# Query-by-state products grouped, two PSUM banks swapped, logits moved in an attention and MLP kernel

## The diff under test

The four query-by-state products of a half leave `attend` and run in a row, in `earlier`: those of the first half behind the first state update, those of the second half behind blocks 0 and 1. The first half's bank is now Y and the second's X. The turn of `xm` stands behind block 7 instead of between blocks 5 and 6. The logits stand behind the first four MLP output blocks, their transposes behind the next four. ScalarE copies both halves before the transposed `xm`. VectorE's and GpSimd's programs stay as they are.

```diff
 # ScalarE
-   nc.scalar.activation(ot[u]..., (X, Y)[u][:, :], ACT.Copy)
+   nc.scalar.activation(ot[u]..., (Y, X)[u][:, :], ACT.Copy)
...
     if f:
         o_copy(0)
+        o_copy(1)
     if b:
         ...                         # x3t copy
     if f:
-        o_copy(1)
 # TensorE
+def earlier(k, u, b):
+    o = (Y, X)[u]
+    pe.wait_ge(s_["qt_done"], k + 1)
+    pe.wait_ge(s_["state"], 2 * (2 * k + u)) if late(k, 1) or u else pe.wait_ge(s_["pool_c"], 4)
+    if late(k, 1):
+        pe.wait_ge(s_["o_done"], 2 * k - 1 + u)
+    if u and b:
+        pe.wait_ge(s_["lny"], 14 * (k - 2) + 1)
+    for q in range(4):
+        g = q // 2
+        mm(o[:, q * P:(q + 1) * P], sx[u][:, g, 4 * (q % 2):4 * (q % 2) + 4, :].rearrange("p h n -> p (h n)"),
+           tile(qt, g, u), start=(q == 0), stop=False, skip_group_check=True)
...
-def attend(k, j, b):
+def attend(k, j):
     u, q = divmod(j, 4)
-    o = (X, Y)[u]
-    ...                             # the waits that earlier() has now
+    o = (Y, X)[u]
     pe.wait_ge(s_["masks"], 8 * k + j + 1)
-    g = q // 2
-    mm(o[:, q * P:(q + 1) * P], sx[u][...], tile(qt, g, u), start=True, stop=False, skip_group_check=True)
...
     update(k, 0, b)
+    earlier(k, 0, b)
...
     attend(k, 0)
     attend(k, 1)
+    earlier(k, 1, b)
     score(k, 2)
     attend(k, 2)
     attend(k, 3)
     update(k, 1, b)
     score(k, 3)
     attend(k, 4)
     attend(k, 5)
+    attend(k, 6)
+    attend(k, 7)
     if b:
         x3_turn()
-    attend(k, 6, b)
-    attend(k, 7, b)
...
 if f:
-    if b:
-        logits()
     otr(k, 0, m)
 if m:
     if f:
-        pe.wait_ge(s_["o_done"], 2 * k + 1)
+        pe.wait_ge(s_["o_done"], 2 * k + 2)
     w2_first(k, range(4 if f else 8))
+if f and b:
+    logits()
 if f:
     otr(k, 1, m)
-if f and b:
-    pe.wait_ge(s_["state"], 4 * k + 3)
-    logits_turn(k)
 if m:
     if f:
         w2_first(k, range(4, 8))
     else:
         w2_part(1, range(TAIL))
+if f and b:
+    pe.wait_ge(s_["state"], 4 * k + 3)
+    logits_turn(k)
```

More of the change, by code:

```diff
@@ L603, in o_copy @@
                         act.wait_ge(s_["pe_otr"], 2 * k)
-                    nc.scalar.activation(ot[u][:, :, :].rearrange("p a n -> p (a n)"), (X, Y)[u][:, :],
+                    nc.scalar.activation(ot[u][:, :, :].rearrange("p a n -> p (a n)"), (Y, X)[u][:, :],
                                          ACT.Copy).then_inc(s_["o_done"], 1)
@@ L1205, in score @@
                 ins.then_inc(s_["pe_sc"], 1)
-            def attend(k, j, b):
-                u, q = divmod(j, 4)
-                o = (X, Y)[u]
-                if q == 0:
-                    pe.wait_ge(s_["state"], 2 * (2 * k + u)) if late(k, 1) or u else pe.wait_ge(s_["pool_c"], 4)
-                    if u == 0:
-                        if b:
[L1215 to L1220, removed]
+            def earlier(k, u, b):
[11 more added lines that the diff above has]
+            def attend(k, j):
+                u, q = divmod(j, 4)
+                o = (Y, X)[u]
                 pe.wait_ge(s_["masks"], 8 * k + j + 1)
-                g = q // 2
-                mm(o[:, q * P:(q + 1) * P], sx[u][:, g, 4 * (q % 2):4 * (q % 2) + 4, :].rearrange("p h n -> p (h n)"),
-                   tile(qt, g, u), start=True, stop=False, skip_group_check=True)
                 for h in range(G):
@@ L1360, in step @@
                     score(k, 1)
-                    attend(k, 0, b)
-                    attend(k, 1, b)
+                    attend(k, 0)
+                    attend(k, 1)
+                    earlier(k, 1, b)
                     score(k, 2)
-                    attend(k, 2, b)
-                    attend(k, 3, b)
+                    attend(k, 2)
+                    attend(k, 3)
                     update(k, 1, b)
                     score(k, 3)
-                    attend(k, 4, b)
-                    attend(k, 5, b)
+                    attend(k, 4)
+                    attend(k, 5)
+                    attend(k, 6)
+                    attend(k, 7)
                     if b:
                         x3_turn()
-                    attend(k, 6, b)
-                    attend(k, 7, b)
                 def logits():
```

## What the kernel has to compute

```
x = x + layernorm(attn_block(layernorm(x)))     # 16 heads, performer attention, MLP of 1024
x = x + layernorm(ffn_block(layernorm(x)))      # shared expert and one of 8 routed experts

phi_q, phi_k = relu(q) + 1e-3, relu(k) + 1e-3   # attention, causal:
kv  = cumsum(einsum('bshm,bshd->bshmd', phi_k, v), axis=1)
num = einsum('bshm,bshmd->bshd', phi_q, kv)
den = einsum('bshm,bshm->bsh', phi_q, cumsum(phi_k, axis=1))
attn = num / den[..., None]
...
logits = x @ gate_w                              # router
```

## The kernel as it stood

| | |
|---|---|
| median of three runs | 1031.32 us (1026.72 to 1036.73) |
| the profiled execution's own time, and its span | 1034.5 us, 1032.5 us |
| TensorE (PE) busy | 931.4 us, 90% |
| VectorE (DVE) busy | 611.4 us, 59% |
| chain that ended last | PE 58%, DVE 14%, GpSimd 11%, issue 10% |
| PE idle ahead of the MLP's first products, until y2t_lo | 22.0 us in all |
| PE query-by-state matmuls (L1223) | 256, 62.4 us |
| DVE masks of the score blocks (L813) | 128, 83.3 us |

### Its profile

The page is one execution under the profiler, slowest core; times in us unless marked ns, Lnnn a source line. Parts: engine busy times, 40 slices in busy tenths (PEclk is TensorE's granted clock), DMA queues, the critical chain, the costliest instruction groups (busy, mean ns, idle before and its releaser), DMA issues.

```text
span 1032.5 us, 19755 instructions
## 1 busy us (share of the span) xinstructions
PE 931.4 (90%) x6654; PEld 738.0 (71%) x6655; DVE 611.4 (59%) x1444; ACT 319.2 (31%) x634; POOL 369.3 (36%) x481
## 2 busy tenths in 40 slices
PE   3799998999999899999989976999999999999996
PEld 2478767777876777787677765999996655555554
DVE  5466677777677667767766536525443544554454
ACT  3143234233323423342342333435442111111110
POOL 2042332333233233323323230652003665556653
PEclk9699999999999999999999977999999999999999
DMA  6121231221213122131312114799212222222221
GB/s 173 22 42 31 83 73 31 56 59 35 67 41 71 30 54 57 33 69 41 71 21 56 49 51 163 151 199 240 65 41 87 83 90 86 83 81 81 86 82 36
DMA packets 67708, 76.72 MB, mean 74 GB/s; under 512 B 9873, under 2 KB 53586, under 8 KB 67666
## 3 DMA queue, kind: packets, MB, share of 16 engines
q1 hardware_dynamic: 59682, 55.64, 22.4%
q0 software_dynamic: 7984, 20.53, 6.9%
HBM read 45.79 MB, written 21.96 MB: 66 GB/s over the span
## 4 chain that ended last, share of the span: by engine, by line
PE 58%; DVE 14%; POOL 11%; issue 10%; ACT 4%; DMA 2%; DVEq 0%; POOLq 0%; SPq 0%; ACTq 0%
PE bank L1179 12%; PE bank L1180 11%; PE bank L1181 11%; PE bank L1203 6%; PE bank L1223 4%; PE bank L1226 4%; PE bank L1244 3%; PE bank L1486 3%; POOL x2b L485 3%; DMA x3t<-scratch_xt 2%; PE bank L1503 2%; DVE st L813 1%; POOL sx L490 1%; ACT y2t_x L574 1%; POOL hh L490 1%
## 5 line engine op out<-in xcount | busy, mean ns | idle before, releaser
L1486 PE MATMUL bank<-ew,qt 128*128 x312 | 140.6, 593 | 0.8 <-ACT qt L673 0.6
L813 DVE TENSOR_TENSOR st<-bank,cs 128x512 f32<-128x512 f32 x128 | 83.3, 683 | 37.9 <-PE bank L1203 37.9
L1179 PE MATMUL bank<-y2t_hi,w_hi 128*128 128x256 f32 x256 | 77.5, 303 | 22.0 <-DVE y2t_lo L854 22.0
L1486 PEld LDWEIGHTS bank<-ew,qt 128*128 128x128 f32 x312 | 56.3, 190 | 57.2 <-issue 57.2
L440 POOL TENSOR_TENSOR ht_lo<-ht_x,ht_hi 128x512 fp32r<-128x512 f32 x64 | 81.6, 1306 | 0.7 <-ACT ht_hi L598 0.7
L1179 PE MATMUL bank<-sx_hi,sgu_hi 128*128 128x256 f32 x256 | 75.1, 293 | 7.0 <-DVE sx_lo L972 4.9
L1503 PEld LDWEIGHTS bank<-ew,st 128*128 128x128 f32 x312 | 59.2, 190 | 25.9 <-issue 19.9
L1179 PE MATMUL bank<-w_hi,ht_hi 128*128 128x256 f32 x256 | 77.6, 303 | 0.0
L1503 PE MATMUL bank<-ew,st 128*128 x312 | 73.8, 379 | 1.5 <-DVE st L1112 1.5
L1180 PE MATMUL bank<-sx_hi,sgu_lo 128*128 128x256 f32 x256 | 74.6, 292 | 0.0
L1181 PE MATMUL bank<-sx_lo,sgu_hi 128*128 128x256 f32 x256 | 74.6, 291 | 0.0
(11 more groups left out here) (210 smaller groups left out, 2449.2 us busy)
## 6 DMA issues: line engine op xcount, KB each, us to landing
qx<-q_hl SPq DMA_DIRECT2D x128, 64.0 KB, 2.4
xin<-in_L_attn_inputs SPq DMA_DIRECT2D x16, 256.0 KB, 2.7
xr<-in_L_attn_inputs SPq DMA_DIRECT2D x16, 256.0 KB, 3.1
scratch_hy<-hh SPq DMA_DIRECT2D x16, 256.0 KB, 2.2
scratch_xn<-xm SPq DMA_DIRECT2D x16, 256.0 KB, 2.6
scratch_xt<-x3t SPq DMA_DIRECT2D x16, 256.0 KB, 3.0
x3t<-scratch_xt SPq DMA_DIRECT2D x16, 256.0 KB, 4.9
ew<-in_L_ffn_rt_gate SPq DMA_DIRECT2D x8, 512.0 KB
```

The source lines that it names most:

```text
L813: nc.vector.tensor_tensor(st[j % 4][:, :, :], (S0, S1)[j % 2][:, :].rearrange("p (h n) -> p h n", h=G), causal.rearrange("p (a n) -> p a n ...
L1179: mm(dst, a[0], b[0], start=start, stop=False)
L1486: ins = mm(bank[2 * par + a][:, :], xst[par][:, c, :], w[:, c, :], start=(c == 0), stop=(c == KC - 1))
```

## Timing with the edit

The edit cost 4.7% of the run time.

The changed kernel took 1083.83 us (median of 4 runs, 1078.23 to 1087.81) against 1032.82 us for the kernel before beside it: ratio 1.0469, 95% interval 1.0419 to 1.052. It is slower by 51 us; 1050 was predicted, and the range ended at 1061.

A forecast was written before the change was run, and what follows sets the result against it. Bound: a chain of waits from the last attention block through logits and VectorE to the attention result's transposes. +1.6 us in each of 13 steps is +21 us, some 3 us given back: 1050 us, range 1037 to 1061.

The forecast's parts named there:

- The gain of the grouping: Attention blocks: moved products shorten them, but the last masks end at 366.30 us, so the gain stays below 1 us.
- The way to the other side: VectorE: normalise of xm shrinks from 2.75 to 0.72 us, masks end 2 us earlier, about 1024 us; faster by over 1%: 0.08.
- The logits' delay: Logits end at about 370.1 us instead of 368.5, moving the attention result's transposes from 373.26 to about 374.9.
- some 3 us given back by the first two steps and the last one: Steps without the chain from logits over VectorE to the transposes: they give back some 3 us of the +21 us.
- The step that failed: TensorE ahead of the attention result's transposes: some 2 us of work, then waiting; +1.6 us in each of 13 steps.

## Review

### Why the direction was right and the size was wrong

The forecast was 1050 us, range 1037 to 1061, and slower by over 1% with a chance of 0.80; the kernel took 1083.83 us, for 1032.82 before.

The main cause of the slowdown is the place of the logits. VectorE's program is in fixed order, and behind the logits stand the normalise, the statistics, both divisions and so av, for which TensorE then waits 2.57 us. With the logits moved alone the kernel took 1072.09 us, ratio 1.0399; with all but that move (the turn of xm and the order of ScalarE's copies put back too) it took 1012.85 us, ratio 0.9863.

In shares of the time before: the grouping with the swapped banks gives back 1.4%; the late logits and the late turn of xm, at full clock, cost 3.4% (1.0198 with TensorE's two waits filled by matmuls of no use, less 0.9863); the clock that falls behind TensorE's waits costs 2.7% (1.0469 less 1.0198). They add up to the 4.7% measured because they are differences along one row of kernels; each ratio has an interval of 0.3 to 0.5% to either side. In a steady step, of 36.17 us before: 0.74 us gained, 2.49 us lost (37.92 less 35.43), 3.08 us lost (41.00 less 37.92). Of the 2.49 us the late turn of xm is some 0.5, an estimate from the 0.50 us that its four transposes took on the way to the logits, and the late logits some 2.0.

- **The gain of the grouping was to be small, below 1 us a step, as the last masks stand behind the normalise of xm.** Right: with the products grouped and the banks swapped alone, a steady step took 35.43 us for 36.17, which is 0.74 us. That normalise took 2.73 us after, 2.75 before, and TensorE stood idle for 1.71 us in front of block 6.
- **The way to the other side, a normalise of xm that shrinks to 0.72 us, did not happen.** GpSimd's work beside it did not move: its four subtractions for ht_lo run from 382.46 to 387.52 us, over the whole normalise, which starts at 383.66. Whether they are why it takes 2.7 us is shown by no run.
- **The logits' delay was to pass in full through VectorE to the transposes of av, 1.6 us later, and everything behind was to shift with it.** Right, at full clock: with TensorE's two waits filled by matmuls of no use the transposes stood at 375.0 us against 374.9 forecast, a step took 37.92 us, 1.75 more than before, and the kernel 1049.34 us. That this is so close to the 1050 forecast is in part chance. The sum had some 3 us given back by the first two steps and the last one; in that kernel the first interval between the adds behind the output projection was 1.4 us shorter than before (33.31 for 34.73), and the last one 1.6 us longer (36.33 for 34.74).
- **The step that failed is the price of TensorE's waits: TensorE was to have "some 2 us of work there and waits for the rest", and this went into the sum as time alone, 1.6 us a step.** The step grew by 4.83 us (41.00 less 36.17): 1.75 for the late chain, and 3.08 for the clock behind the waits, of which the prediction says nothing. The granted clock was 1.00 before. In the changed kernel it was 0.50 from 388.0 to 391.3 us, behind the 1.71 us wait for the masks, and 0.55 from 397.8 to 401.6, behind the 2.57 us wait for av. The work in these stretches lies on the chain, so it moved the logits a second time, by 1.6 us, and the projection behind. From the transposes of xm to the logits it took 3.94 us, and 2.46 with the waits filled, which is 1.5 us; the rest of the 3.08 stands behind the transposes of av. The range was too narrow for the same reason: nothing in it stood for the clock.

The Trainium skill, in "TensorE: Matmul & The Clock Gate", section "What's actually happening", says that a gate passes a part of the clock's pulses by how busy TensorE has been of late, with two levels, 1.2 and 2.4 GHz. The trace agrees on the levels: an MLP matmul starts every 0.21 us at a granted clock of 0.50, every 0.12 us at 1.00.

What stays open: which waits bring the clock down. Before, TensorE idled for up to 1.7 us for y2t_lo in each step at 1.00. With the longer wait filled, a wait of 1.70 to 1.73 us for the masks, with shorter ones ahead of it, was followed by a fall in eight of nine steady steps. The wait of 2.57 us for av was followed by one in seven of nine with the masks' wait filled, and in five of nine with only the logits moved. So the length of a wait alone does not tell.

Also, 6.3 of the 53.3 us between the two profiled spans stand behind the last add of the attention phase (445.3 against 439.0 us), where no code changed. In the five other kernels this part took 435.5 to 436.8 us, so it does not come with the logits' place or with the grouping alone; its cause is not known. Between the changed kernel and the one with both waits filled, 9.4 of 38.6 us of profiled span stand there, so the clock's share of 2.7% may hold some of it; the 3.08 us a steady step do not.

### What to carry to other kernels

Before work is moved behind other work on a busy engine, look at what another engine's fixed program puts behind it: here some 2 us of matmuls ahead of the logits delayed a chain of 4.8 us on VectorE, and the move cost 4% by itself. When a change opens waits on TensorE, price them twice, as time and as the clock that may fall behind them: here 3.08 us a step, more than the 1.75 us by which a step grew at full clock. A test is to fill the wait with matmuls of no use and see whether the kernel gets faster. And take a change of several parts apart: the grouping with the swapped banks, alone, is 1.4% faster than the kernel before.

### What the runs showed of the hardware that was not expected

- Useless work made the kernel faster: 32 matmuls more in a step took it from 41.00 to 37.92 us, as the granted clock rose from 0.92 to 1.00.
- A wait of 1.70 to 1.73 us on TensorE, with the longer wait filled, was followed by a stretch at a lower granted clock in eight of nine steps, down to 0.50 over 3 us; one of 1.60 us elsewhere in the step, before the change, by none.
- The same wait does not cost the same in each step. The 2.57 us wait for av was followed by a fall of the clock in five of nine steps with only the logits moved and in seven of nine with the masks' wait filled. On average the two waits cost 1.40 and 1.17 us a step each alone and 3.08 us together.
